# Moving the per-head mean of Q and K from VectorE to ScalarE in a fused attention block

## The edit

The step `mean` is taken off VectorE's list and put on ScalarE's: in tile 0 behind `evac3`, in every later tile between `evac1` of this tile and `evac2`. It is now an activation (Identity with scale 1/64) in place of a multiplication. All that wait for it (`kcen`, `varq`, `qcen`, `stats` of the next tile, `ffn0`) wait on ScalarE's semaphore in place of VectorE's.

```diff
@@ schedule
             Vs += [(1, 'bnst'), (1, 'aggr'), (1, 'xn'), (0, 'red0'), (0, 'red1'),
-                   (0, 'red2'), (0, 'red3'), (0, 'mean'), (0, 'varq'), (0, 'vark'),
+                   (0, 'red2'), (0, 'red3'), (0, 'varq'), (0, 'vark'),
...
                    (i - 1, 'rcp'), (i - 1, 'normw'),
-                   (i, 'mean'), (i, 'red0'), (i, 'red1'), (i, 'varq'), (i, 'qcen'), (i, 'qmul')]
+                   (i, 'red0'), (i, 'red1'), (i, 'varq'), (i, 'qcen'), (i, 'qmul')]
...
-                   (0, 'evac2'), (0, 'evac3'),
+                   (0, 'evac2'), (0, 'evac3'), (0, 'mean'),
...
             Ss += [(i - 1, 'exp0'), (i, 'evac0'), (i - 1, 'exp1'), (i, 'evac1'),
-                   (i, 'evac2'), (i - 1, 'PTe'), (i, 'evac3'),
+                   (i, 'mean'), (i, 'evac2'), (i - 1, 'PTe'), (i, 'evac3'),
@@ VectorE
-            def e_mean(t):
-                vector.wait_ge(ST, T(t, 'stats'))
-                if t >= 2:
-                    vector.wait_ge(SPl, G(t - 2, 'kcen'))
-                ev('mean', t, vector.tensor_scalar(out=m_qk[t % 2][:, :], in0=P_ST[:, 0:32],
-                                                   scalar1=1.0 / HD, scalar2=None, op0=ALU.mult))
-
@@ ScalarE
+            def e_mean(t):
+                scalar.wait_ge(ST, T(t, 'stats'))
+                if t >= 2:
+                    scalar.wait_ge(SPl, G(t - 2, 'kcen'))
+                ev('mean', t, scalar.activation(out=m_qk[t % 2][:, :], in_=P_ST[:, 0:32],
+                                                func=AF.Identity, bias=cst[:, 1:2], scale=1.0 / HD))
+
@@ in kcen, varq, qcen, stats (of t - 1) and ffn0, each on its own engine
-                wait_ge(SV, V(t, 'mean'))
+                wait_ge(SS, S(t, 'mean'))
```

More of the change, by code:

```diff
@@ L231, in e_kcen @@
             def e_kcen(t):
-                gpsimd.wait_ge(SV, V(t, 'mean'))
+                gpsimd.wait_ge(SS, S(t, 'mean'))
                 gpsimd.wait_ge(SS, S(-1, 'sign'))
@@ L337, in e_varq @@
                 vector.wait_ge(SV, V(t, 'red1'))
-                vector.wait_ge(SV, V(t, 'mean'))
+                vector.wait_ge(SS, S(t, 'mean'))
                 vsync(vector.tensor_tensor(out=m2[:, 0:16], in0=m_qk[t % 2][:, 0:16],
@@ L437, in _ @@
             disp = {'qTzms': e_qTzms, 'PTzms': e_PTzms, 'bnst': e_bnst, 'aggr': e_aggr,
-                    'xn': e_xn, 'mean': e_mean, 'varq': e_varq, 'vark': e_vark,
+                    'xn': e_xn, 'varq': e_varq, 'vark': e_vark,
                     'qcen': e_qcen, 'qmul': e_qmul, 'kmul': e_kmul,
@@ L580, in e_attnTe @@
                 ev('attnTe', t, scalar.copy(out=at_sb[:, :], in_=P_C[:, 0:1024]))
-            disp = {'sign': e_sign, 'lnx': e_lnx, 'rstdx': e_rstdx, 'xnTe': e_xnTe,
+            disp = {'sign': e_sign, 'lnx': e_lnx, 'rstdx': e_rstdx, 'xnTe': e_xnTe, 'mean': e_mean,
                     'kTe': e_kTe, 'lnq': e_lnq, 'rsq': e_rsq, 'lnk': e_lnk, 'rsk': e_rsk, 'PTe': e_PTe,
@@ L645, in e_stats @@
                 if t >= 1:
-                    tensor.wait_ge(SV, V(t - 1, 'mean'))
+                    tensor.wait_ge(SS, S(t - 1, 'mean'))
                     tensor.wait_ge(SS, S(t - 1, 'silu0'))
@@ L655, in e_ffn @@
                 if n == 0:
-                    tensor.wait_ge(SV, V(t, 'mean'))
+                    tensor.wait_ge(SS, S(t, 'mean'))
                     dst = P_ST[:, 0:512]
```

## What the kernel has to compute

```python
xn = layernorm(x)                                  # x: 4 x 4096 x 1024
q, k, v = split(xn @ W_qkv)                        # windows of 64 tokens, 16 heads of 64
q = layernorm(q, ln_gamma, ln_beta)                # per head, over 64 elements
k = layernorm(k, ln_gamma, ln_beta)
attn = softmax(einsum('bqhd,bkhd->bhqk', q * (8/64), k))
s = einsum('bhqk,bkhd->bqhd', attn, v) @ W_proj + b_proj
g = silu(xn @ sign(W_ffn).T)
out = x + s * g
```

## The kernel as it stood

| | |
|---|---|
| time, median of 2 runs | 472.68 us (472.07 to 473.28) |
| the profiled execution's own time | 472.42 us |
| its span on the slowest core | 470.8 us (467.2 to 470.8 over the cores) |
| TensorE busy (matmul) | 359.2 us, 76% of the span |
| VectorE busy | 289.2 us, 61%, 426 instructions |
| ScalarE busy | 249.7 us, 53%, 379 instructions |
| GpSimd busy | 191.3 us, 41% |

### Its profile

One profiled execution on the slowest core, in us unless ns is written; L12 is line 12 of the kernel. 1 busy time (PEld: TensorE's weight loads), 2 busy tenths in 40 slices (PEclk: granted clock), 3 DMA queues, 4 the chain that ended last, 5 costly groups with the idle time before them and its releaser, 6 DMA issues.

```text
span 470.8 us, 9067 instructions; the slowest of 8 cores (467.2 to 470.8 us)
## 1 busy us (share of the span) xinstructions
PE 359.2 (76%) x3072; PEld 174.2 (37%) x3072; DVE 289.2 (61%) x426; ACT 249.7 (53%) x379; POOL 191.3 (41%) x124
## 2 busy tenths in 40 slices
PE   0035306799899999999999899999999999899741
PEld 0001002444444444444444444444444444444320
DVE  1300595576767676767676767676767676776611
ACT  0203032757575757575757575756575656566620
POOL 5000003063636363636363536363636363636403
PEclk9998657899999999999999999999999999999956
DMA  7999999000202020202020202020201010101011
GB/s 171 264 240 151 247 159 152 3 1 1 91 1 91 1 90 2 89 2 90 2 90 0 92 2 90 1 90 1 90 1 46 3 45 1 47 2 47 0 46 45
DMA packets 13805, 30.51 MB, mean 65 GB/s; under 512 B 1216, under 2 KB 7360, under 8 KB 13760
## 3 DMA queue, kind: packets, MB, share of 16 engines
q0 software_dynamic: 7280, 8.39, 12.6%
q1 hardware_dynamic: 5328, 17.34, 11.1%
q10 hardware_dynamic: 1152, 4.19, 2.8%
HBM read 29.92 MB, written 8.39 MB: 81 GB/s over the span
## 4 chain that ended last, share of the span: by engine, by line
PE 31%; DVE 22%; ACT 15%; issue 12%; DMA 10%; POOL 7%; DVEq 1%; POOLq 1%; ACTq 0%
PE P_A L636 13%; PE P_C L732 11%; DMA wqkv_sb<-wqkv 10%; POOL sq_sb L228 6%; DVE sumsq L331 4%; DVE qkn L368 4%; DVE qkn L379 4%; ACT qk_sb L507 4%; ACT PTz_sb L542 3%; DVE wsum_sb L289 3%; ACT L557 3%; ACT E_sb L557 3%; DVE negM L405 2%; PE P_C L695 2%; PE P_B L683 2%
## 5 line engine op out<-in xcount | busy, mean ns | idle before, releaser
L636 PE MATMUL P_A<-wqkv_sb,xnT 128*128 128x512 bf16 x768 | 182.8, 392 | 40.6 <-DMA wqkv_sb<-wqkv 23.4
L228 POOL TENSOR_TENSOR sq_sb<-qk_sb 128x512 bf16<-128x512 f32 x64 | 71.9, 1124 | 132.7 <-ACT qk_sb L507 84.6
L636 PEld LDWEIGHTS P_A<-wqkv_sb,xnT 128*128 128x128 bf16 x768 | 72.6, 100 | 130.2 <-issue 58.1
L245 POOL TENSOR_TENSOR sg_sb<-s_bf,g_sb 128x1024 bf16<-128x1024 bf16 x16 | 34.0, 2123 | 122.1 <-ACT xnT L496 93.4
L732 PE MATMUL P_C<-wproj_sb,at_sb 128*128 128x512 bf16 x256 | 60.0, 389 | 1.4 <-ACT at_sb L580 1.4
L507 ACT COPY qk_sb<-P_A 128x512 f32<-128x512 f32 x64 | 37.4, 586 | 36.9 <-PE P_A L636 36.5
L234 POOL TENSOR_TENSOR qkc_sb<-qk_sb,m_qk 128x1024 f32<-128x1024 f32 x16 | 45.1, 2821 | 4.2 <-DVE m_qk L325 4.2
L405 DVE TENSOR_REDUCE negM<-P_C 128x1 f32<-128x512 f32 x32 | 20.6, 686 | 32.8 <-ACT v_sb L509 31.8
L411 DVE TENSOR_REDUCE S<-E_sb 128x8 f32<-128x512 bf16 x32 | 21.9, 685 | 30.4 <-ACT E_sb L557 30.4
L331 DVE TENSOR_REDUCE sumsq<-sq_sb 128x8 f32<-128x512 bf16 x64 | 40.3, 670 | 0.2 <-POOL sq_sb L228 0.2
L368 DVE TENSOR_TENSOR qkn<-qkc_sb,rstdqk 128x1024 bf16<-128x1024 f32 x16 | 22.6, 1415 | 23.0 <-ACT rstdqk L520 22.9
(11 more groups left out here) (59 smaller groups left out, 460.8 us busy)
## 6 DMA issues: line engine op xcount, KB each, us to landing
y<-out_sb SPq DMA_DIRECT2D x16, 512.0 KB, 3.0
x_sb<-x SPq DMA_DIRECT2D x15, 512.0 KB, 5.3
wqkv_sb<-wqkv POOLq DMA_DIRECT2D x6, 1024.0 KB, 43.8
qkc_sb<-wffnT ACTq DMA_DIRECT2D x8, 512.0 KB, 11.0
wproj_sb<-wproj POOLq DMA_DIRECT2D x1, 2048.0 KB, 74.9
x_sb<-x SPq DMA_DIRECT2D x2, 256.0 KB, 8.3
bprojf_sb<-bproj SPq DMA_DIRECT2D x1, 512.0 KB, 15.9
eye_sb<-eye SPq DMA_DIRECT2D x1, 32.0 KB, 14.1
```

The lines of the kernel that those rows point to most:

```text
L228: ev(f'sq{g}', t, gpsimd.tensor_tensor(out=sq_sb[:, g * 512:(g + 1) * 512], in0=src, in1=src, op=ALU.mult))
L245: ev('gate2', t, gpsimd.tensor_tensor(out=sg_sb[:, :], in0=s_bf[:, :], in1=g_sb[t % 2][:, :], op=ALU.mult))
L636: ins = tensor.matmul(out=dst, lhsT=xnT[t % 2][:, k * 128:(k + 1) * 128], rhs=wqkv[:, k, n * 512:(n + 1) * 512], start=(k == 0), stop=(k = ...
```

## A guess before measuring

The order of ScalarE's work was taken to set when Q is normalized, with VectorE ahead by about 2.0 us; 15 tiles x 0 us left the time at 472.6 us, range 469.6 to 475.2 us.

## Timing with the edit

New time over old: 0.9957, so close to no change.

| | before | after |
|---|---|---|
| time, median | 472.57 us (10 runs) | 470.61 us (11 runs) |
| the profiled execution's own time | 472.42 us | 471.59 us |
| its span, slowest core | 470.8 us | 469.9 us |
| spans over the cores | 467.2 to 470.8 us | 466.1 to 469.9 us |

The ratio is 0.9957, 95% interval 0.9944 to 0.997: 2.0 us faster, a small gain that is clear of the measurement.

A forecast was written before the change was run, and what follows sets the result against it.

The forecast's parts named there:

- 15 tiles of 0 us each: Sum over the tiles: moving `mean` ends no wait sooner in any tile, so the time stays at 472.6 us.
- slack of about 2.0 us: Between `varq` on VectorE and `lnq` on ScalarE: Q's variance lies ready about 2.0 us, about 2.2 us after the change.
- idle stretch of ScalarE of 1.34 us: Ahead of `evac2` on ScalarE: `mean` takes 0.3 to 0.6 us there and fits, some 0.7 to 1.0 us left.
- change of ScalarE's function table: Identity between Exp and Ln reloads tables, 2 x 1.28 us in 15 tiles, up to 38 us, 511 us; held unlikely.
- the chain of waits: Case that the waits passing through `mean` on VectorE set the time: 15 x 0.18 us = 2.7 us off, 469.9 us.

## Afterwards

### Why the prediction was right, and what it left out

The prediction said 472.6 us, within 469.6 to 475.2 us, and no change over 2%. The time was 470.61 us, ratio 0.9957, so the range and the side were right. But the sum, 15 tiles of 0 us each, missed a gain of 2.0 us that is clear of the measurement.

**What was right.** The prediction read a slack of about 2.0 us between the variance of Q on VectorE and the Ln on ScalarE that takes it, and concluded that VectorE's 0.18 us for `mean` were not worth anything. The slack is there after the change as well: 2.06 us where it was 1.97 us, so it grew by 0.1 us and not by the 0.2 us forecast. And with `mean` on ScalarE but VectorE's list filled up to its old length the kernel took 473.02 us against 473.10 us, ratio 1.0002 (0.9988 to 1.0016). It placed `mean` in an idle stretch of ScalarE of 1.34 us, with 0.7 to 1.0 us left: the operation took 0.32 us and 0.87 us were left. It held a change of ScalarE's function table unlikely: the loads stayed 15 and 15.

**What failed.** The step "15 tiles x 0 us" took one tile for all tiles: the prediction read its waits in a single tile, and it held the gain there to be nothing. It counted the time of the operation that moved and the waits around it, and not that three instructions leave VectorE's list. The main cause of the measured 2.0 us is this: one VectorE instruction in 128, waits counted, starts about 0.35 us late, for nothing that the program makes it wait for, and where in the tile it falls depends on the count. Before, a tile has 64 VectorE instructions, so the late one was always the write of the normalized tile in every second tile. What comes behind it there, the product for K, the key transposes and the next products on TensorE, sets the tile's time, and 23.47 us became 23.77 us. Seven tiles were long for this cause. On the slowest cores profiled, six of them became short, which makes 1.75 us; the seventh stayed at 23.75 us, because ScalarE's Exp for K (`rsk`) began 0.28 us late in it. The first period of the row was 0.17 us shorter too, for a cause that was not traced. With 61 instructions to a tile the late one falls on another instruction each time, mostly where VectorE waits or is ahead anyway.

That this is the count and not `mean` was shown from both sides. Giving the places back with waits that were already met took the gain away (ratio 1.0002). Leaving `mean` on VectorE and moving the list once, by 30 such waits in the start-up, gave nearly all of it (471.44 us against 473.10 us, ratio 0.9961, 0.9946 to 0.9976). Moving it by 6 places put the late start on the variance of K, still in the busy stretch; the long tiles stayed, at 23.65 us, and the kernel took 472.55 us (ratio 0.9984, 0.9969 to 1.000).

**A right number for a wrong reason.** The prediction also gave 469.9 us for the case that the chain of waits, which passed through `mean`, was right: 15 x 0.18 us. That is near the measured time, and a reader of the two times alone would take it for the cause. Two things rule it out: the short tiles took 23.47 us with `mean` on VectorE as well as without it, and nearly the same gain came with `mean` left where it was, from 30 waits in the start-up.

The pattern could have been seen ahead of the prediction: in the chain of waits of the kernel before, the product for K (line 379) begins 5.83 us after that for Q (line 368) in one tile and 6.13 us after it in the next, which is enough to see two kinds of tile. The gain itself would still have needed the count.

### What to carry to other kernels

When a small edit moves the time by a few tenths of a per cent and the slack says it should not, compare the period of every tile and not one tile: here alternating periods of 23.47 and 23.77 us led to a single instruction that started late for no reason in the program. Before such a gain is put down to the operation that was moved, fill its place with waits that are already met, or shift the whole list by some: neither lengthened the short tiles here (23.47 us with and without the waits), and they part the work from the count. Where an engine's instructions for one tile, waits included, divide 128, as the 64 did here, see on which instruction the count falls; in this kernel it cost 0.30 us in every second tile.

### What the runs showed of the hardware

- The Trainium skill, page "Runtime: NRT & Kernel Launch", section "Instruction fetch mechanics", says that an engine's instructions are fetched in blocks of 16 KiB, 256 instructions, and that crossing a block is mostly hidden.
- ScalarE and GpSimd show single late starts of nearly the same size, for instance 0.28 us on ScalarE's `rsk`. It came in the 11th period in the three kernels with `mean` on VectorE and in the 15th in the two with `mean` on ScalarE, so its place goes with ScalarE's list. Their counts were not worked out, and no run isolated them.

```profile
q8 instruction: 26, 0.43, 0.4%
q14 instruction: 19, 0.16, 0.1%
```
